# The end of a network chunk as a program of its own, transfers of second parts from ScalarE's queue, and zero products in the tail

## What was changed

The last six steps of a network chunk (product, statistics, rstd, normalisation, turn, copy) become a program "tail" with its own place in the tables. They get banks of their own, 2 and 3 for the first chunk and 6 and 7 for the second, and the second chunk's first product waits for the first chunk's last GELU where it waited for its final copy. For batches 0, 4 and 6 ScalarE's queue issues the transfers of the second parts. The rows of a stack that hold maxima are set back to zero at step 1 of a projection, by a semaphore of their own, where that stood at step 3 in front of the transfers of the first parts. TensorE gets bf16 products of zeros into bank 2, which nobody reads, in the last batch of local attention 1 (2, 3 and 3 of them) and of the gated network (2, 4, 5, 4 and 2). All tables of order are written anew; of these only the piece of TensorE's is shown in which the first chunk ends.

```diff
@@ -75,6 +75,14 @@
     if value > 0:
         engine.wait_ge(sem, value)
 
+
+
+def keep_busy(nc, to, zeros, times):
+
+    parts = zeros.bitcast(BF16)
+    for _ in range(times):
+        nc.tensor.matmul(to.rearrange("p (a n) -> p a n", a=4), parts,
+                         parts.rearrange("p (a n) -> p a n", a=1).to_broadcast([P, 4, P]), start=True, stop=True)
 
 
...
 RING = 4
+LAID_BY_ACT = (0, 4, 6)
 
 STACK_DMAS = [Q_PARTS.count(part) + K_PARTS.count(part) for part in range(3)]
 V_WIDTH = HD + 1
...
-        return 16 * (STACK_DMAS[part] * (m + 1) + (max(m - RING + 1, 0) if part == 0 else 0))
+        return 16 * STACK_DMAS[part] * (m + 1)
 
     def take_misc(self, pe, left_at):
 
...
@@ -270,26 +280,29 @@
                     sp.wait_ge(self.filled_by_dve, 2 * (m + 1))
                 elif m < RING:
                     sp.wait_ge(self.filled_by_pool, 2 * (m - 1) + 1)
-                else:
-                    sp.wait_ge(self.sk_done, 2 * UNITS * (m - RING + 1))
-                    sp.dma_start(self.q_stacks[m % RING][MAX_PLACE:P:MAX_STEP, :, :], self.no_max[:, :, :]).then_inc(self.stack_in[0], 16)
-            for which, stack, order in ((0, self.q_stacks[m % RING], Q_PARTS), (1, self.k_stacks[m % RING], K_PARTS)):
-                for place, p in enumerate(order):
-                    if p == part:
-                        sp.dma_start(stack[place:P:PLACES, :, :], self.qk_part[:, part, which, :]).then_inc(self.stack_in[part], 16)
+            self.lay_parts(sp, m, part)
 
         for m in self.batches(layer):
             for step in range(PROJECT_STEPS):
+                if step == 1 and m >= RING:
+                    sp.wait_ge(self.sk_done, 2 * UNITS * (m - RING + 1))
+                    sp.dma_start(self.q_stacks[m % RING][MAX_PLACE:P:MAX_STEP, :, :], self.no_max[:, :, :]).then_inc(self.max_cleared[m % RING], 16)
                 if step == 3:
                     sp.wait_ge(self.part1, m + 1)
                     stack_part(m, 0)
-                if step == 6:
+                if step == 6 and m not in LAID_BY_ACT:
                     sp.wait_ge(self.part2, m + 1)
                     stack_part(m, 1)
                 if step == 7:
                     sp.wait_ge(self.part3, m + 1)
                     stack_part(m, 2)
                 yield
+
+    def lay_parts(self, queue, m, part):
+        for which, stack, order in ((0, self.q_stacks[m % RING], Q_PARTS), (1, self.k_stacks[m % RING], K_PARTS)):
+            for place, p in enumerate(order):
+                if p == part:
+                    queue.dma_start(stack[place:P:PLACES, :, :], self.qk_part[:, part, which, :]).then_inc(self.stack_in[part], 16)
 
     def project_tensor(self, pe, layer):
...
@@ -396,6 +409,11 @@
                     act.wait_ge(self.rest_done, m + 1)
                     at_least(act, self.stack_in[1], self.stacked(m - 1, 1))
                     nc.scalar.copy(self.qk_part[:, 1, :, :], self.qk_rest[:, :, :]).then_inc(self.part2, 1)
+                    if m in LAID_BY_ACT:
+                        act.wait_ge(self.part2, m + 1)
+                        act.wait_ge(self.filled_by_dve, 2)
+                        at_least(act, self.sk_done, 2 * UNITS * (m - RING + 1))
+                        self.lay_parts(act, m, 1)
                 yield
 
...
                     for part in range(3):
                         pe.wait_ge(self.stack_in[part], self.stacked(n + 1, part))
+                    if n + 1 >= RING:
+                        pe.wait_ge(self.max_cleared[(n + 1) % RING], 16)
                 if b3:
                     if u % 4 == 0:
...
         self.ps1, self.ps2 = (psum[:, BANK * i:BANK * (i + 1)] for i in (6, 7))
         self.psh = [self.ps1, self.ps2]
-        self.psy = self.ps1.rearrange("p (t d) -> p t d", d=D)
-        self.psz = self.ps2
+        self.psy = [psum[:, BANK * i:BANK * (i + 1)].rearrange("p (t d) -> p t d", d=D) for i in (2, 6)]
+        self.psz = [psum[:, BANK * i:BANK * (i + 1)] for i in (3, 7)]
 
         self.raw_in = [sems(f"{n}_in") for n in ("w1", "w2", "h1", "h2")]
...
             yield None, 0, 0
         for c in range(CHUNKS):
-            for step in ", ".join(("round 0, split 0", self.UP, self.FIRST, self.SECOND, self.TAIL)).split(", "):
+            for step in ", ".join(("round 0, split 0", self.UP, self.FIRST, self.SECOND)).split(", "):
                 kind, m = step.split()
                 yield kind, c, int(m)
+
+    def tail_steps(self):
+
+        for c in range(CHUNKS):
+            for step in self.TAIL.split(", "):
+                yield step.split()[0], c
 
     def tensor(self, pe):
...
                     pe.wait_ge(self.x_split, c + 1)
                     pe.wait_ge(self.weights_split, 2)
-                    at_least(pe, self.x_written, c)
+                    at_least(pe, self.gelu_done, 2 * HB * c)
                 else:
                     pe.wait_ge(self.hid0_whole, HB * c + m)
...
-            elif kind == "y":
+            yield
+
+    def tail_tensor(self, pe):
+        nc = self.nc
+
+        for kind, c in self.tail_steps():
+            if kind == "y":
                 pe.wait_ge(self.gelu_done, 2 * HB * (c + 1))
+                if c == 0:
+                    pe.wait_ge(self.before.exp_done, 2 * UNITS * BATCH)
                 for t in range(CT):
                     for k in range(HB):
-                        nc.tensor.matmul(self.psy[:, t, :], self.hid2[:, k, P * t:P * t + P], self.w3[:, k, :],
+                        nc.tensor.matmul(self.psy[c][:, t, :], self.hid2[:, k, P * t:P * t + P], self.w3[:, k, :],
                                          start=(k == 0), stop=False)
-                    mm = nc.tensor.matmul(self.psy[:, t, :], self.of_chunk(c)[:, P * t:P * t + P],
+                    mm = nc.tensor.matmul(self.psy[c][:, t, :], self.of_chunk(c)[:, P * t:P * t + P],
                                           self.consts["ident"][:, :], start=False, stop=True)
                 mm.then_inc(self.y_done, 1)
             elif kind == "turn":
                 pe.wait_ge(self.ln.z_ready, CT * (c + 1))
                 for t in range(CT):
-                    mm = nc.tensor.transpose(self.psz[:, P * t:P * t + P], self.ln.z[:, t, :], self.consts["ident"][:, :])
+                    mm = nc.tensor.transpose(self.psz[c][:, P * t:P * t + P], self.ln.z[:, t, :], self.consts["ident"][:, :])
                 mm.then_inc(self.zt_done, 1)
             yield
...
                 nc.scalar.activation(self.hid2[:, m, :], self.psh[m % 2], ACT.Gelu,
                                      scale=self.scales[:, 3, m:m + 1]).then_inc(self.gelu_done, 1)
-            elif kind == "take":
+            yield
+
+    def tail_scalar(self, act):
+        nc = self.nc
+
+        for kind, c in self.tail_steps():
+            if kind == "take":
                 act.wait_ge(self.zt_done, c + 1)
-                nc.scalar.copy(self.of_chunk(c), self.psz).then_inc(self.x_written, 1)
+                nc.scalar.copy(self.of_chunk(c), self.psz[c]).then_inc(self.x_written, 1)
             yield
 
...
                 dve.wait_ge(self.gelu_done, 2 * HB * c + m + 1)
                 write_rest(nc, self.hid1[:, 1, m, :], self.whole[:, m % 2, :], self.hid1[:, 0, m, :]).then_inc(self.rest_done, 1)
-            elif kind == "stats":
+            yield
+
+    def tail_vector(self, dve):
+        nc = self.nc
+
+        for kind, c in self.tail_steps():
+            if kind == "stats":
                 dve.wait_ge(self.y_done, c + 1)
-                self.ln.find_stats(nc, dve, self.psy, c + 1)
+                self.ln.find_stats(nc, dve, self.psy[c], c + 1)
             elif kind == "apply":
                 at_least(dve, self.zt_done, c)
-                self.ln.apply(nc, dve, self.psy, c + 1)
+                self.ln.apply(nc, dve, self.psy[c], c + 1)
             yield
 
...
         self.misc_bank = banks[0]
         self.misc = banks[0].all
+        self.unread = bank(2)
         self.prob_ps = bank(4)
         self.pv = bank(1)[:, 0:4 * V_ROW].rearrange("p (t e d) -> p t e d", t=2, e=2)
...
 
         def turn_heads(m, half):
+            if m == 2 * BATCH - 1 and half:
+                keep_busy(nc, self.unread, self.consts["zeros"][:, :], 2)
             pe.wait_ge(self.scaled, PAIRS * m + 2 * half + 2)
             self.misc_bank.take(pe, (self.o_ready, 2 * m + half + 1))
...
 
+            if m == 2 * BATCH - 1 and pair == PAIRS - 1:
+                keep_busy(nc, self.unread, self.consts["zeros"][:, :], 3)
             pe.wait_ge(self.prob_taken, PAIRS * m + pair + 1)
             if pair == 0:
...
             else:
+                if m == 2 * BATCH - 1:
+                    keep_busy(nc, self.unread, self.consts["zeros"][:, :], 3)
                 pe.wait_ge(self.o_ready, 2 * (m + 1))
                 self.misc_bank.take(pe, (self.out_written, m + 1))
                 for p in range(PAIRS):
...
 
+    def keep_busy(self, c, times):
+        if c == 2 * BATCH - 1:
```

(31 more changed lines are left out.)

## What the kernel has to compute

```python
# x: 4 batches of 256 tokens of width 128; each part is followed by x = layernorm(x + part(x))
attention 0: qkv = x @ w_qkv; rotary on q, k; 16 heads of 8; softmax(q k^T * 8**-0.5) v; @ w_proj
network:     h = silu(x @ w1 * s1) * (x @ w2 * s2)     # 128 -> 512
             h = gelu(h @ h1 * s); h = gelu(h @ h2 * s)  # 512 -> 512, exact gelu
             y = h @ w3 * s3                             # 512 -> 128
attention 1: the same form as attention 0, with biases and a head mask, no rotary
local 0, 1:  x1 = x1 + local_attention(shift(x1))      # 8 heads of 64, windows of 64 with the one before
gated 0, 1:  h = layernorm(shift(x1)); a, g = split(h @ w1 + b1); x1 = x1 + (a * gelu(g)) @ w2 + b2
out = layernorm(x + x1)
```

## Baseline

| | |
|---|---|
| time, median of 3 runs | 470.09 us (469.32 to 472.19) |
| the profiled execution: time, span of its slowest core | 470.47 us, 468.4 us |
| spans of the eight cores | 464.6 to 468.4 us |
| TensorE (PE) busy | 384.3 us, 82% of the span |
| VectorE (DVE) busy | 335.2 us, 72% |
| ScalarE (ACT) busy | 296.2 us, 63% |
| GpSimd (POOL) busy | 195.6 us, 42% |
| mean granted TensorE clock on that core | 0.955 of full speed |

### One profiled run, no edit

How to read it: one execution, slowest core, us unless ns; L and a number is a source line. 1 busy time by engine, 2 the same in 40 slices (tenths; PEclk the granted TensorE clock), 3 DMA queues, 4 the chain that set the end, 5 groups by cost and what they waited for, 6 DMA issues and landing times. The chain is left out here.

```text
span 468.4 us, 10215 instructions; the slowest of 8 cores (464.6 to 468.4 us)
## 1 busy us (share of the span) xinstructions
PE 384.3 (82%) x3624; PEld 261.0 (56%) x3624; DVE 335.2 (72%) x750; ACT 296.2 (63%) x601; POOL 195.6 (42%) x291
## 2 busy tenths in 40 slices
PE   3587777799967999637898988898989999998863
PEld 2323343358845667313454556677768777776653
DVE  6387978773035553657799777899899898986645
ACT  1425565785315431745567758889989997979552
POOL 1886731110011030211338584775677484751112
PEclk9999889999988999878899989999999999999987
DMA  7924120000001102351100124011010101010000
GB/s 201 225 64 69 43 65 10 3 4 1 0 0 37 35 0 73 96 146 42 33 4 5 25 52 143 13 25 36 2 36 2 36 2 38 0 36 4 24 22 22
DMA packets 26707, 19.61 MB, mean 42 GB/s; under 512 B 4225, under 2 KB 23298, under 8 KB 26658
## 3 DMA queue, kind: packets, MB, share of 16 engines
q1 hardware_dynamic: 26658, 18.97, 16.3%
HBM read 8.54 MB, written 0.52 MB: 19 GB/s over the span
## 5 line engine op out<-in xcount | busy, mean ns | idle before, releaser
L588 DVE TENSOR_REDUCE attention_row_max<-psum 128x2 f32<-128x512 f32 x128 | 81.4, 683 | 28.2 <-PE psum L490 27.2
L619 ACT ACTIVATE attention_prob<-psum 128x512 f32<-128x512 f32 x128 | 70.0, 596 | 31.9 <-PE psum L495 31.4
L490 PE MATMUL psum<-attention_k_stack,attention_q_stack 64*128 64x256 bf16 x256 | 47.4, 302 | 23.2 <-DVE attention_row_max L588 13.2
L1416 POOL TENSOR_TENSOR local_qk<-local_terms 128x256 f32<-128x256 f32 x64 | 48.1, 773 | 22.0 <-DVE local_terms L1235 21.8
L1428 POOL TENSOR_TENSOR local_rlength<-local_length_held,base_minus_half 128x8 f32<-128x8 f32 x32 | 54.1, 1690 | 2.7
L1367 ACT ACTIVATE local_prob_q<-psum,local_bias,local_rlength 128x128 f32<-128x128 f32 x128 | 48.3, 462 | 5.2 <-DVE local_bias L1272 4.9
L85 PE MATMUL psum<-local_w_qkv_parts,local_shifted_parts 128*128 128x512 f32 x144 | 46.4, 432 | 2.2 <-DVE local_shifted_parts L90 1.2
L490 PEld LDWEIGHTS psum<-attention_k_stack,attention_q_stack 64*128 64x128 bf16 x256 | 16.0, 98 | 56.4 <-DVE attention_row_max L588 33.5
L85 PE MATMUL psum<-network_hid,network_h_parts 128*128 128x512 f32 x192 | 46.7, 397 | 0.0
L495 PE MATMUL psum<-attention_q_stack,attention_k_stack 64*128 64x256 bf16 x256 | 43.9, 288 | 0.8 <-ACT attention_prob L619 0.7
L1235 DVE TENSOR_TENSOR local_terms<-psum,local_rotary 128x512 f32<-128x512 f32 x64 | 40.9, 680 | 1.3 <-ACT local_squares L1322 1.2
(11 more groups left out here) (189 smaller groups left out, 943.1 us busy)
## 6 DMA issues: line engine op xcount, KB each, us to landing
attention_q_stack<-attention_qk_part SPq DMA_DIRECT2D x48, 64.0 KB, 2.1
attention_k_stack<-attention_qk_part SPq DMA_DIRECT2D x48, 64.0 KB, 2.1
local_v_middle<-local_v SPq DMA_DIRECT2D x12, 132.0 KB, 2.4
local_w_qkv<-in_local_w_qkv SPq DMA_DIRECT2D x2, 768.0 KB, 9.1
network_whole<-in_ffn_h SPq DMA_DIRECT2D x1, 1024.0 KB, 9.1
network_hid<-in_ffn_h SPq DMA_DIRECT2D x1, 1024.0 KB, 12.1
gated_w<-in_gated_w SPq DMA_DIRECT2D x2, 384.0 KB, 3.5
local_v_middle<-local_late_v SPq DMA_DIRECT2D x4, 132.0 KB, 2.3
```

The source lines that it names most:

```text
L490: return nc.tensor.matmul(self.scores_q[e][:, qt, :], q[first:first + GROUP_ROWS, u, P * qt:P * qt + P], k[first:first + GROUP_ROWS, u, :] ...
L588: nc.vector.tensor_reduce(self.row_max[(n + 1) % 2][:, :, 2 * u + e], self.scores_q[e], AX.X, ALU.max).then_inc(self.max_found, 1)
L619: nc.scalar.activation(self.prob[u % 4][:, e, :, :], self.scores_k[e], ACT.Exp, scale=float(HD) ** -0.5).then_inc(self.exp_done, 1)
L1416: nc.gpsimd.tensor_tensor(to[:, :, e, :], own[:, :, e, :], other[:, :, 1 - e, :], ALU.add).then_inc(self.added, 1)
```

## Expected

TensorE was taken to bound most of the kernel, elsewhere a chain through several engines. 470.1 - 5.2 - 1 + 1 - 1 - 1 gave about 463 us, set at 464 for possible waiting in attention 1; 458 to 470 for 8 in 10.

## Timing with the edit

Change in run time: -1.3%.

| | before | after |
|---|---|---|
| time, median | 471.06 us (469.32 to 472.19, 4 runs) | 464.88 us (464.37 to 465.05, 4 runs) |
| ratio to before | | 0.987, 95% interval 0.9833 to 0.9908 |
| spans of the eight cores in the profiled execution | 464.6 to 468.4 us | 456.8 to 463.1 us |
| TensorE busy, slowest core | 384.3 us, 82% | 390.8 us, 84% |
| VectorE, ScalarE, GpSimd busy | 335.2, 296.2, 195.6 us | 333.3, 297.4, 194.5 us |

The kernel is 6.2 us faster by these four executions of each.

A forecast was written before the change was run, and what follows sets the result against it.

The forecast's parts named there:

- The wait at the chunk border, 5.2 us, goes: Between attention 0's last batch at 134.03 us and the rounding of the second chunk's input at 139.20: 5.2 us saved.
- 1 us of clock is saved behind the border: From 136 to 142 us, granted clock 0.51: six products took 2.73 us against 1.66 later, about 1 us to save.
- 1 us is given back, as the first chunk's end now shares TensorE with the second chunk: At the chunk border: the first chunk's tail shares TensorE with the second chunk and delays batch 4, costing 1 us.
- TensorE is full behind the border, so the gain is kept: From the border to the second chunk's end: TensorE has no idle time, so some 5 us count as kept.
- Second queue and early zero rows, 1 us, as nothing shows that the queue is what batch 4 waits for: Start of attention 1, TensorE busy 2.99 of 10 us from 200 to 210: shorter laying of stacks saves 1 us.
- The zero products, 1 us: Last 20 us, where the clock falls to 0.80 and 0.64: zero products in waits hold the clock, saving 1 us.
- The other side: the new order and attention 1 absorb the gain, 472 us: After 240 us local attention and network steps block each other, and attention 1 absorbs the gain: 472 us; no separate chance given.

## Afterwards

### Why the prediction came true in its total and not in its parts

The main cause of the measured 6.2 us, as far as the runs rank the parts, is that the second chunk of the network starts where attention 0 ends, 5.5 us earlier than before. With the chunk's start alone put back in sequence the changed kernel takes 468.36 us, ratio 0.9973 to the kernel before instead of 0.987, which is 4.8 us. Two other parts come so near that the intervals do not set them apart: 4.6 us for the products of zeros and 3.9 us for the transfers from ScalarE's queue. And the earlier start pays only together with the rest. Moved alone in the old order it made the kernel slower: 473.96 us against 469.98.

Point by point:

- *The wait at the chunk border, 5.2 us, goes.* Right: the rounding comes at 133.1 us instead of 138.6 (medians of eight cores).
- *1 us of clock is saved behind the border.* About right: the second chunk's first six products take 1.67 us, the median over the cores, against 2.93 us both before and in the changed kernel with the chunk's start put back. They are 1.3 us shorter.
- *1 us is given back, as the first chunk's end now shares TensorE with the second chunk.* Hardly: the first chunk's final copy ends at 138.3 us, against 138.1 with the chunk's start put back. The measured 4.8 us holds both terms.
- *TensorE is full behind the border, so the gain is kept.* This step failed as a reason. What TensorE ran next was set by a fixed order in which steps of attention 1 stand between those of the chunk, and their data depend on the first chunk's result, which came no earlier. With the chunk's start alone moved, 5.6 us of lead at its rounding had become 0.6 us of delay at its last GELU. The changed kernel keeps 4.3 us of it. That batch 4's operands arrive sooner is part of the reason: with all second parts given to SyncE's queue the last GELU ends 6.6 us later. That its order puts batch 5's projection later is the other part by the timelines, and was not run alone.
- *Second queue and early zero rows, 1 us, as nothing shows that the queue is what batch 4 waits for.* This term was mis-sized. With the second parts given back to SyncE the kernel takes 467.66 us (0.9952 instead of 0.987), 3.9 us more: TensorE then waits 3.8 us for batch 4's stack where it waited 1.3 (4.70 and 1.26 on core 1), with the second chunk behind it, and the twelve products after the wait take 5.1 us where they took 3.0, at a lower clock. In the kernel before TensorE does not wait for that stack at all: twelve products of the chunk's second layer stand ahead of the scores. In the new order the scores stand first, so a wait that was hidden holds up the chunk. The early zero rows were not measured alone.
- *The zero products, 1 us.* This term was mis-sized too, in the same direction: without them the kernel takes 469.08 us (0.9967 instead of 0.987), 4.6 us more. It was sized on the clock of the kernel before, 0.80 and 0.64 in two stretches. Without the zeros, the new order has 0.67 and 0.65 in neighbouring stretches of 5 us, and 28.4 to 30.5 us pass from the last local probabilities to the end instead of 26.8.
- *The other side: the new order and attention 1 absorb the gain, 472 us.* It did not come about in the changed kernel, but it was near. The kernel before with the chunk's start moved and the new order only up to the network's end took 472.21 us against 469.19.

So 464 us was forecast, and that the measured 464.88 us lies so near is luck: two terms that were too small by about 3 us each met a loss that was not in the sum. The three single removals cost 4.8, 3.9 and 4.6 us, 13.3 together, while the whole change gains 6.2. Each of these is a difference of two ratios, uncertain by about 0.5% or 2.4 us, worked out from their intervals, and all three share the 0.987, which rests on four executions of each kernel. The plain differences of the times to 464.88 us are smaller, 3.5, 2.8 and 4.2 us, 10.5 together; that is still more than the whole gain. The difference may be that the parts need one another, or what the new order costs without them. How it divides is open: the new tables without all three were not run. Of the order's cost one piece is shown, the tail without zeros, 1.6 to 3.7 us longer than before, 3.3 on the median core.

A second pause of the kernel before, in which TensorE waits 6.88 us near 202 us because ScalarE waits for local attention's weights, also goes in the changed kernel. Moving that step alone closed the pause to 1.50 us and brought the maxima of batch 5 forward by 5.4 us (1.6 of them stood there before the place of the edit), yet the time was the same, 469.39 us against 469.98. The lead was lost where the moved work now stands between row maxima of batch 7. Alone it is no cause of the gain. What it gives in the changed kernel, where VectorE does that work about 12 us earlier than in this run, was not measured: the lead grows from 4.3 to 7.4 us across the pause and is 5.7 us at the end of attention 1.

By the Trainium skill, page "DMA: Bandwidth & Descriptors", section "Issuing engines are not separate DMA queues", transfers from several engines interleave on the same 16 DMA engines, and a second issuing engine saves only the sequencer's time to start them, "usually small relative to the DMA itself". The trace agrees that the transfers interleave, as those of both engines land in turn, each about 2.0 us after its issue. One issue of 0.6 us is small against these 2.0 us here too, but twelve stand in a row before a product that needs all twelve: from the first issue to the last landing 9.9 us pass with SyncE alone and 6.4 us with both (core 1).

By the same Trainium skill, page "TensorE: Matmul & The Clock Gate", section "HAM oscillation — how this bites in real kernels", a stretch of waits lets the clock gate fall, and the next burst of products starts at half rate. The trace agrees: in the tail without zeros the granted clock of two stretches is 0.67 and 0.65, between the two levels of 1.2 and 2.4 GHz, and with zeros in the waits it is 1.00.

### What to carry to other kernels

In a kernel whose engines follow fixed orders, an earlier start is kept only if all that stands between its steps comes earlier too: before counting a gain, look up in the orders what stands there and where its data come from. A part measured alone can be slower although the whole needs it, so take single parts out of the whole as well as putting them in alone. And an equal length of a stage before and after does not show that nothing in it matters; two opposite effects can hide there, and the granted clock tells them apart.

### What the runs showed of the hardware

- Issuing is work of the issuing engine: four transfers from ScalarE took 1.20 us for two and 1.27 us for the other two, and ScalarE's next copy came 2.57 us after its last one, with nothing else done.
- Products of zeros in the waits of a thin chain held the granted clock at 1.00 where it was 0.67 and 0.65. They made the last stretch 3.3 us shorter on the median core, and the kernel 4.6 us by the ratios, so what they delayed of the real products was less than what they gave.
- Twelve products of 128x512 behind the wait for batch 4's stack took 5.42 us on core 1 where TensorE had stood idle for 4.70 us, with a granted clock of 0.57 in that stretch, and 3.02 us where it had stood idle for 1.26, with 1.00.
- The eight cores run the same program on data of the same shape and end up to 6.3 us apart (456.8 to 463.1 us). The metric is the last of them, so a gain of 7.2 us on the median core, in one execution of each kernel, stands beside 6.2 us in the median time.
